# Splitting the next layer's W_v and W_o in pieces of 256 columns over 24 slots, and its q and k weights in three loads eight slots apart

## The chip, the cores and the metric

The kernel runs on one core of a Trainium2 chip. The metric is device microseconds of one execution, the median over several. An execution under the profiler gives the trace; it is one execution of its own and is timed for itself.

## The reference, cut to what matters

The input is x, 8 x 128 tokens of 256 features, and a context of the same tokens with 128 features. Two layers follow each other; each is a cross attention and an expert network, both on a normalized x and both added to x:

```python
x = x + _L0_xattn_ref(_layernorm(x), ctx, Wq, Wk, Wv, Wo, gq, gk)   # 16 heads of 128
x = x + _L0_ffn_ref(_layernorm(x), gate_weight, w_gate, w_up, w_down)  # 28 experts, 6 per token
x = x + _L1_xattn_ref(_layernorm(x), ctx, Wq, Wk, Wv, Wo, gq, gk)   # weights of its own
x = x + _L1_ffn_ref(_layernorm(x), ...)                             # 7 experts, 2 per token, and a shared one

# attention                                    # experts of layer 0
q = rmsnorm((h @ Wq), gq); k = rmsnorm((c @ Wk), gk)    h = silu(x @ wg) * (x @ wu)
out = softmax(q k^T / sqrt(D)) @ (c @ Wv)               y = y + w_tok[:, None] * (h @ wd)
return out @ Wo
```

## The kernel before, in words

One program runs on five engines that step through fixed orders of their own and meet at semaphores: PE multiplies, ACT and DVE read its results, POOL issues the indirect DMAs, SP the direct ones. Nothing reorders the work: what stands in front on an engine is done first.

Attention is computed with high and low parts: each weight is rounded to the format R (`wvH`, `woH`, ...), the remainder is kept beside it (`wvL`, `woL`, ...), and `mm3` (lines 246 to 248) makes three products of the two. So W_v and W_o of layer 1 have to be split before layer 1 begins: ACT casts the high part, DVE subtracts it from the raw weight. They lie in four groups (`NG`) of 512 columns of W_v and 1024 of W_o, and their products (`m_mul(1, g_)`) are the first work of layer 1 on PE.

Between the attention of layer 0 and that of layer 1 stands the stage that the change touches, the expert loop of layer 0 (`m0_pe`, `m0_act`, `m0_dve`, `m0_pool`, and the loop over `SLOTS` in the block of SP). The tokens' 6 x 1024 choices are sorted by expert into 75 slots of up to 128 rows. A slot goes through

- POOL: `gather_x` (L920) brings the 128 rows, several slots ahead,
- PE: `turn_x` (L1057) transposes them, ACT's `take_x` (L1127) copies them,
- PE: `gate_up` (L1067), ACT's `silu` (L1132), DVE's `mul` (L1277),
- PE: `turn_h` (L1075), DVE's `take_h` (L1282) copies hT,
- PE: `down` (L1084), ACT's `take_y` (L1138) scales and copies y, POOL's `scatter_y` (L930) stores it.

In each turn of the loop PE does `turn_h(s-1)`, `turn_x(s+1)`, `gate_up(s)`, `down(s-1)`; ACT does `take_x(s+1)`, `silu(s)`, `take_y(s-1)`; DVE does `take_h(s-1)`, `weigh(s+1)` (L1290, L1294), `mul(s)`. PE and SP load registers every `RUN` = 6 slots.

SP loads an expert's weights (608 KB, L1659) into one of four buffers as soon as the slot four earlier is done (`y_done`), and only where a new expert begins; otherwise the DMA is skipped by its condition. In order between these loads stand:

```python
VO_AT = {12: 0, 24: 1, 36: 2, 48: 3}          # slot: group
if s_ in VO_AT: vo_high_act(1, VO_AT[s_])     # end of ACT's turn: L393, L394
if s_ in VO_AT: vo_low(1, eng, VO_AT[s_], "wvo_l")   # end of DVE's turn: L398, L399
if s_ == max(VO_AT) + 6:                      # SP, slot 54
    sp.wait_ge(AT[1]["wvo_l"], NG)
    for part in range(3): load_q_k(1, part)
```

`vo_low` waits for the high part of the same group. The raw q and k weights (`wq_raw`, `wk_raw`) lie where the raw W_v and W_o of layer 1 lay, so `load_q_k(1, ...)` has to wait for the last subtraction. Its parts are 512 columns of W_q and W_k (512 and 256 KB), the next 512, and the last 1024 (1024 and 512 KB); part 2 waits until part 0 has landed, as both count on one semaphore.

Of the kernel before, what the change touches and what calls it, by code (L numbers as in the profile page):

```python
# [15 lines left out]
ALU = mybir.AluOpType  # L16
# [10 lines left out]
NG = HEADS // HG  # L27
# [9 lines left out]
TOK = TILES * P  # L37
NONE = 16384
RUN = 6
WB, XB, YBUF = 4, 4, 3  # L40
MAGIC = 12582912.0
E1, TOP1 = 7, 2
# [14 lines left out]
def f(ap):  # L57

    return ap.bitcast(FP32)


def program(nc, d):
    ctx = ExitStack()
    with ctx:
# [49 lines left out]
        WqH, WqL, WkH, WkL, woH, woL, wvH, wvL, MH, ML, xsH, xsL = ([None, None] for _ in range(12))  # L114
# [119 lines left out]
        AT = [{**U, **sems(f"at{k}", "wqk_in0 wqk_in1 wvo_in0 wvo_in1 wvo_h wvo_l mh ml m_mm wqk_h wq_l wk_l")} for k in range(2)]  # L234
# [146 lines left out]
        def wv_of(L, g_):  # L381
            return wv_raw[L][:, g_ * HG:(g_ + 1) * HG, :]

        def wo_of(L, g_):
            return wo_raw[L][:, g_ * HG:(g_ + 1) * HG, :]

        def vo_arrived(L, eng, g_):
            if g_ % 2 == 0:
                eng.wait_ge(AT[L][f"wvo_in{g_ // 2}"], 32)

        def vo_high_act(L, g_):
            vo_arrived(L, nc.scalar, g_)
            nc.scalar.copy(wvH[L][g_], wv_of(L, g_))  # L393
            nc.scalar.copy(woH[L][g_], wo_of(L, g_)).then_inc(AT[L]["wvo_h"], 1)  # L394

        def vo_low(L, eng, g_, done):
            eng.wait_ge(AT[L]["wvo_h"], g_ + 1)
            eng.tensor_tensor(wvL[L][g_], wv_of(L, g_), f(wvH[L][g_]), ALU.subtract)  # L398
            eng.tensor_tensor(woL[L][g_], wo_of(L, g_), f(woH[L][g_]), ALU.subtract).then_inc(AT[L][done], 1)  # L399

        def m_mul(L, g_):

            S, eng = AT[L], nc.tensor
            if L == 0:
                eng.wait_ge(S[("wvo_l2", "wvo_l")[g_ % 2]], g_ // 2 + 1)
            else:
                eng.wait_ge(S["wvo_l"], g_ + 1)
            if L == 0 and g_ == 2:
                eng.wait_ge(LN["l"], TILES)
            if L == 0 and g_ == 3:  # L410
                eng.wait_ge(S["ml"], 2)
            if L and g_ == 0:
                eng.wait_ge(M0s["hT"], SLOTS)
            if L and g_ == 1:
                eng.wait_ge(M0s["xT"], SLOTS)
            if L and g_ == 2:
                eng.wait_ge(M0s["y_cp"], SLOTS)
            if L and g_ == 3:
                eng.wait_ge(S["ml"], 4)
            for i in range(HG):  # L420
                last = mm3(eng, ps[:, M_BANKS[L][g_][i // 2], (i % 2) * DIM:(i % 2 + 1) * DIM], wvH[L][g_][:, i, :], wvL[L][g_][:, i, :],
                           woH[L][g_][:, i, :], woL[L][g_][:, i, :], True, True)
                if i % 2:
                    last.then_inc(S["m_mm"], 1)
# [602 lines left out]
        def m0_pe():  # L1027
# [67 lines left out]
            for s_ in range(SLOTS + 1):  # L1095
# [6 lines left out]
                if s_:  # L1102
                    down(s_ - 1)
                if s_ % RUN == 0 and s_ + 1 < SLOTS:
                    buffers(s_ + 1, min(RUN, SLOTS - s_ - 1))

# [9 lines left out]
                    last = nc.scalar.activation(hotS[t % 2][:, k, :], hot_f[t % 2][:, k, :], ACT.Copy, scale=value[:, t, k:k + 1])  # L1116
                last.then_inc(S["hot"], 1)

        VO_AT = {12: 0, 24: 1, 36: 2, 48: 3}

        def m0_act():
            S, eng = M0s, nc.scalar

            def take_x(s_):
                eng.wait_ge(S["x_tr"], s_ + 1)
                wait(eng, S["gu_done"], s_ - 1)
                nc.scalar.copy(xT_f[s_ % 2], ps[:, XTB[s_ % 2], 0:DIM].rearrange("p (c n) -> p c n", c=CH)).then_inc(S["xT"], 1)  # L1127

            def silu(s_):
                eng.wait_ge(S["gu_done"], s_ + 1)  # L1130
                wait(eng, S["mul"], s_ - 1)
                nc.scalar.activation(sg_f[s_ % 2], ps[:, G0B[s_ % 2], 0:M0], ACT.Silu).then_inc(S["silu"], 1)  # L1132

            def take_y(s_):
                eng.wait_ge(S["y_done"], s_ + 1)
                wait(eng, y_out[s_ % YBUF], 16 * (s_ // YBUF))
                eng.wait_ge(S["w_sum"], s_ + 1)
                nc.scalar.activation(y_f[s_ % YBUF], ps[:, Y0B[s_ % 2], 0:DIM], ACT.Copy,  # L1138
                                     scale=w_sum[:, s_ % 4:s_ % 4 + 1]).then_inc(S["y_cp"], 1)

            take_x(0)
            for s_ in range(SLOTS + 1):
                if s_ + 1 < SLOTS:
                    take_x(s_ + 1)
                if s_ < SLOTS:
                    silu(s_)
                if s_:
                    take_y(s_ - 1)
                if s_ in VO_AT:
                    vo_high_act(1, VO_AT[s_])  # L1150

        def m0_gate_dve():

# [117 lines left out]
        def m0_dve():  # L1271
            S, eng = M0s, nc.vector

            def mul(s_):
                eng.wait_ge(S["silu"], s_ + 1)
                wait(eng, S["h_tr"], s_ - 1)
                nc.vector.tensor_tensor(h_f[s_ % 2], ps[:, G0B[s_ % 2], M0:PAIR], sg_f[s_ % 2], ALU.mult).then_inc(S["mul"], 1)  # L1277

            def take_h(s_):
                eng.wait_ge(S["h_tr"], s_ + 1)  # L1280
                wait(eng, S["y_done"], s_ - 1)
                nc.vector.tensor_copy(hT_f[s_ % 2][0:HALFM], ps[0:HALFM, HTB[s_ % 2], 0:2 * P].rearrange(  # L1282
                    "p (c n) -> p c n", c=2)).then_inc(S["hT"], 1)

            def weigh(s_):
                eng.wait_ge(x_in0[s_ % XB], 16 * (s_ // XB + 1))
                if s_ == 0:
                    eng.wait_ge(S["e_row"], 6)
                wait(eng, S["w_sum"], s_ - 1)
                nc.vector.scalar_tensor_tensor(w_mul[:, s_ % 2, :], row0[:, 0:E0], e_all[:, s_:s_ + 1], x_slot[s_ % XB][:, DIM:XROW],  # L1290
                                               ALU.is_equal, ALU.mult).then_inc(S["w_mul"], 1)
                eng.wait_ge(S["w_mul"], s_ + 1)
                wait(eng, S["y_cp"], s_ - 3)
                nc.vector.tensor_reduce(w_sum[:, s_ % 4:s_ % 4 + 1], w_mul[:, s_ % 2, :], AX.X, ALU.add).then_inc(S["w_sum"], 1)  # L1294

            weigh(0)
            for s_ in range(SLOTS + 1):
                if 0 <= s_ - 1:
                    take_h(s_ - 1)
                if s_ + 1 < SLOTS:  # L1300
                    weigh(s_ + 1)
                if s_ < SLOTS:
                    mul(s_)
                if s_ in VO_AT:
                    vo_low(1, eng, VO_AT[s_], "wvo_l")


        U1, Z1, D1, G1, B1 = 0, 2, 4, 6, 7
# [277 lines left out]
        def _(sp):  # L1586
# [13 lines left out]
            def load_q_k(L, part):  # L1600

                c_ = (slice(0, UNIT), slice(UNIT, 2 * UNIT), slice(2 * UNIT, INNER))[part]
                done = AT[L][f"wqk_in{part % 2}"]
                if part == 2:
                    sp.wait_ge(done, 32)
                sp.dma_start(wq_raw[:, :, c_], by_row(d[f"wq{L}"], CH)[:, :, c_]).then_inc(done, 16)
                sp.dma_start(wk_raw[:, c_], d[f"wk{L}"][:, c_]).then_inc(done, 16)
# [38 lines left out]
            for s_ in range(SLOTS):  # L1646
                if s_ % RUN == 0:
                    if s_:
                        sp.wait_ge(M0s["e_row"], 5)
                    count = min(RUN, SLOTS - s_)  # L1650
                    e_ = held(mybir.EngineType.SP, 0, s_, count, E0 - 1)
                    if s_ == 0:
                        sp.dma_start(w_slot[:, 0:1, :], d["w0"][bass.ds(e_[0], 1)].rearrange("e p n -> p e n")).then_inc(w_in[0], 16)
                        sp.wait_ge(M0s["e_row"], 5)
                    new = held(mybir.EngineType.SP, 1, s_, count, 1)
                    at = held(mybir.EngineType.SP, 2, s_, count, WB - 1)
                if s_:
                    wait(sp, M0s["y_done"], s_ - WB + 1)
                    sp.dma_start(w_slot[:, bass.ds(at[s_ % RUN], 1), :], d["w0"][bass.ds(e_[s_ % RUN], 1)].rearrange("e p n -> p e n"),  # L1659
                                 cond=new[s_ % RUN] > 0).then_inc(w_in[s_ % WB], 16)  # L1660
                if s_ == 0:
                    sp.wait_ge(M0s["cw"], 1)
                    sp.dma_start(xs_d[:, DIM:XROW].rearrange("(t p) n -> p t n", p=P), cw).then_inc(M0s["cw_out"], 16)
                if s_ == max(VO_AT) + 6:
                    sp.wait_ge(AT[1]["wvo_l"], NG)
                    for part in range(3):
                        load_q_k(1, part)
            for i in range(YBUF):
                sp.wait_ge(y_out[i], 16 * len(range(i, SLOTS, YBUF)))
            for t in range(TILES):  # L1670
# [150 lines left out]
```

## Time and profile before

| | us |
|---|---|
| median of 3 runs (lowest, highest) | 938.28 (937.49, 939.97) |
| the profiled execution | 947.95 |
| its span | 945.4 |
| PE busy in the span | 834.5 (88%) |
| DVE, ACT, POOL busy | 601.0, 578.9, 542.0 |

The chain of work that ended last, followed back from the last instruction, is by engine 63% PE, 12% DVE, 7% POOL and 5% ACT. The expert loop of layer 0 runs from about 300 to 536 us of the span. Rows of the timeline give the start, the length, the engine, the line and the operation, with the number of merged instructions behind the x; in brackets is how long the engine had stood idle and what ended that. The profiled execution is 1% longer than the runs without a profile.

### The profile page before, as it was taken

What the parts mean: (1) busy time and instruction counts of PE and PEld (TensorE: products, weight loads), DVE (VectorE), ACT (ScalarE), POOL (GpSimd) and SP (SyncE); (2) the same over time, 40 slices, a digit from 0 to 9 for tenths busy, and PEclk for the clock granted to TensorE, in tenths of its full rate; (3) what the DMA queues carried; (4) which work ended last, traced back from release to release, by engine and by line L of the source; (5) the groups of instructions that cost most, each with busy time, mean ns of one, the idle gap of its engine ahead of it and who ended that gap; (6) DMA issues with size and microseconds to landing.
All of it is one profiled execution on the core that took longest, in us unless ns stands there. A gap on an engine that the chain in (4) does not pass through costs nothing.

```text
span 945.4 us, 16401 instructions
## 1 busy us (share of the span) xinstructions
PE 834.5 (88%) x4830; PEld 696.5 (74%) x4830; DVE 601.0 (64%) x1333; ACT 578.9 (61%) x1462; POOL 542.0 (57%) x578
## 2 busy tenths in 40 slices
PE   3799999999726988889879858999999997999997
PEld 3679999998624666666556647888888986788886
DVE  6867777777374444243424466888888764677765
ACT  4888888887224444244424458888888861655552
POOL 4776666766102667567647457667676656355530
PEclk9999999999955999799989969999999998999999
DMA  9230000000012445455540131111001001011001
GB/s 310 74 109 7 2 7 8 7 7 7 6 38 57 161 149 182 158 182 186 198 161 10 35 100 34 35 34 34 2 2 67 1 1 46 22 59 42 33 0 44
DMA packets 33488, 61.88 MB, mean 65 GB/s; under 512 B 7398, under 2 KB 22780, under 8 KB 33408
## 3 DMA queue, kind: packets, MB, share of 16 engines
q1 hardware_dynamic: 26208, 47.61, 15.2%
q0 software_dynamic: 7200, 13.31, 4.3%
q8 instruction: 38, 0.62, 0.3%
q14 instruction: 42, 0.34, 0.1%
HBM read 84.93 MB, written 12.04 MB: 103 GB/s over the span
## 4 chain that ended last, share of the span: by engine, by line
PE 63%; DVE 12%; POOL 7%; issue 7%; ACT 5%; DMA 4%; SPq 2%; DVEq 0%; POOLq 0%; ACTq 0%
PE ps L246 12%; PE ps L248 11%; PE ps L247 11%; PE ps L1067 8%; PE ps L1084 6%; PE ps L515 4%; POOL small_sb L786 3%; PE ps L1075 2%; PE ps L565 2%; DMA F_sb<-w 2%; PE ps L529 2%; PE ps L524 1%; PE ps L1057 1%; SPq L911 1%; ACT F_sb L620 1%
## 5 line engine op out<-in xcount | busy, mean ns | idle before, releaser
L246 PE MATMUL ps<-R_sb 128*128 128x256 f32 (+1 forms) x808 | 289.4, 358 | 24.1 <-DVE R_sb L726 5.0
L247 PE MATMUL ps<-R_sb 128*128 128x256 f32 (+1 forms) x808 | 276.0, 342 | 0.0
L248 PE MATMUL ps<-R_sb 128*128 128x256 f32 (+1 forms) x808 | 275.9, 341 | 0.0
L246 PEld LDWEIGHTS ps<-R_sb 128*128 128x128 f32 x808 | 157.3, 195 | 41.0 <-issue 14.1
L248 PEld LDWEIGHTS ps<-R_sb 128*128 128x128 f32 x808 | 157.1, 194 | 17.2
L247 PEld LDWEIGHTS ps<-R_sb 128*128 128x128 f32 x808 | 158.0, 196 | 11.2
L786 POOL TENSOR_TENSOR small_sb<-small_sb 128x8 f32<-128x8 f32 x64 | 105.3, 1645 | 78.5 <-DVE small_sb L703 78.3
L620 ACT ACTIVATE F_sb<-ps,small_sb 128x128 f32<-128x128 f32 x256 | 114.4, 464 | 32.4 <-POOL small_sb L780 31.2
L1067 PE MATMUL ps<-F_sb 128*128 (+1 forms) x300 | 110.5, 494 | 10.0 <-DMA F_sb<-w 10.0
L920 POOL DMA_INDIRECT F_sb<-xs,x_row_sb x75 | 77.1, 1027 | 65.8 <-DVE y_row_sb L1269 32.0
L930 POOL DMA_INDIRECT yt<-F_sb,y_row_sb x75 | 76.0, 1014 | 53.9 <-DVE small_sb L1290 25.7
L1084 PE MATMUL ps<-F_sb 88*128 (+1 forms) x300 | 81.8, 396 | 9.7 <-DVE F_sb L1282 9.7
L1084 PEld LDWEIGHTS ps<-F_sb 88*128 88x128 f32 x300 | 59.5, 200 | 33.2 <-issue 14.7
L1277 DVE TENSOR_TENSOR F_sb<-ps,F_sb 128x176 f32<-128x176 f32 x75 | 25.6, 341 | 89.9 <-ACT F_sb L1132 89.9
L1067 PEld LDWEIGHTS ps<-F_sb 128*128 128x128 f32 x300 | 55.0, 204 | 29.4 <-issue 14.9
L515 PEld LDWEIGHTS ps<-F_sb 128*128 128x128 f32 x512 | 67.0, 192 | 9.0 <-issue 4.0
L788 POOL TENSOR_TENSOR F_sb<-F_sb,small_sb 128x512 f32<-128x512 f32 x64 | 69.2, 1082 | 5.0
L805 POOL TENSOR_TENSOR F_sb<-F_sb,small_sb 128x512 f32<-128x512 f32 x64 | 67.4, 1053 | 7.4 <-DVE small_sb L721 7.4
L1132 ACT ACTIVATE F_sb<-ps 128x176 f32<-128x176 f32 x75 | 23.8, 318 | 76.5 <-PE ps L1067 76.5
L515 PE MATMUL ps<-F_sb 128*128 128x128 f32 x512 | 68.1, 276 | 2.8 <-ACT F_sb L620 2.7
L1138 ACT ACTIVATE F_sb<-ps,small_sb 128x256 f32<-128x256 f32 x75 | 35.5, 473 | 56.0 <-PE ps L1084 56.0
L257 POOL TENSOR_TENSOR R_sb<-F_sb,small_sb 128x512 fp32r<-128x512 f32 x24 | 32.2, 1341 | 55.9 <-PE ps L248 38.7
(218 smaller groups left out, 1655.2 us busy)
## 6 DMA issues: line engine op xcount, KB each, us to landing
F_sb<-w SPq DMA_DIRECT2D x75, 608.0 KB
F_sb<-w SPq DMA_DIRECT2D x8, 770.0 KB, 4.3
F_sb<-yt SPq DMA_DIRECT2D x8, 768.0 KB, 4.5
F_sb<-wo SPq DMA_DIRECT2D x4, 1024.0 KB, 8.8
F_sb<-wvT SPq DMA_DIRECT2D x4, 512.0 KB, 6.6
F_sb<-wq SPq DMA_DIRECT2D x4, 512.0 KB, 8.6
F_sb<-wq SPq DMA_DIRECT2D x2, 1024.0 KB, 7.2
F_sb<-xs,x_row_sb POOLq DMA_INDIRECT x75, 3.0
```

The costliest lines, as they stand in the source:

```text
L246: nc.tensor.matmul(out, lH, rH, start=start, stop=False, skip_group_check=True)
L247: nc.tensor.matmul(out, lH, rL, start=False, stop=False, skip_group_check=True)
L248: return nc.tensor.matmul(out, lL, rH, start=False, stop=stop, skip_group_check=True)
L515: last = nc.tensor.matmul(heads(SB)[:, i, :], qT[:, i, :], kT[:, i, :], start=True, stop=True, skip_group_check=True)
L620: last = nc.scalar.activation(probs[par][:, i, :], heads(SB)[:, i, :], ACT.Exp, bias=nbias[:, ug, i:i + 1], scale=rms[:, ug, i:i + 1], acc ...
L786: nc.gpsimd.tensor_tensor(rms[:, ug, :], ms[:, ug, :], m_half, ALU.pow).then_inc(S["rms"], 1)
L788: nc.gpsimd.tensor_tensor(k_tok[par], k_tok[par], per_head(rms[:, ug, HG:2 * HG]), ALU.mult).then_inc(S["k_sc"], 1)
L805: nc.gpsimd.tensor_tensor(probs[par], probs[par], per_head(rinv[:, ug, :]), ALU.mult).then_inc(S["p_norm"], 1)
L920: eng.indirect_dma_start(out=x_slot[s_ % XB], out_offset=None, in_=xs_d[:, :], in_offset=bass.IndirectOffsetOnAxis(ap=x_row[:, s_:s_ + 1], ...
L930: eng.indirect_dma_start(out=yt_d[:, :], out_offset=bass.IndirectOffsetOnAxis(ap=y_row[:, s_:s_ + 1], axis=0), in_=y_f[s_ % YBUF], in_offs ...
L1067: last = nc.tensor.matmul(ps[:, G0B[s_ % 2], 0:PAIR], xT_f[s_ % 2][:, ch, :], wide, start=ch == 0, stop=ch == CH - 1, skip_group_check=True)
L1084: last = nc.tensor.matmul(ps[:, Y0B[s_ % 2], 0:DIM], hT_f[s_ % 2][0:HALFM, c_, :], wide, start=c_ == 0, stop=c_ == 1, skip_group_check=True)
```

## The change

The four splits of a whole group go. In each of the slots 4 to 27 ACT now casts one piece of 256 columns at the end of its turn and DVE subtracts it at the end of its own: two pieces of a group's W_v, four of its W_o, six per group. The semaphores count pieces, and `m_mul(1, g_)` waits for `PIECES * (g_ + 1)`. SP issues part 0 of the q and k weights at slot 34, part 1 at slot 42, part 2 at slot 50.

```diff
+QK_AT = {34: 0, 42: 1, 50: 2}
...
-                eng.wait_ge(S["wvo_l"], g_ + 1)
+                eng.wait_ge(S["wvo_l"], PIECES * (g_ + 1))
...
-        VO_AT = {12: 0, 24: 1, 36: 2, 48: 3}
+        VO_FROM, PIECES = 4, 6
+
+        def vo_piece(s_):
+
+            n = s_ - VO_FROM
+            if not 0 <= n < NG * PIECES:
+                return None
+            g_, i = n // PIECES, n % PIECES
+            if i < 2:
+                h = slice(2 * i, 2 * i + 2)
+                return g_, i, wvH[1][g_][:, h, :], wvL[1][g_][:, h, :], wv_of(1, g_)[:, h, :]
+            h = slice(i - 2, i - 1)
+            return g_, i, woH[1][g_][:, h, :], woL[1][g_][:, h, :], wo_of(1, g_)[:, h, :]
...
-                if s_ in VO_AT:
-                    vo_high_act(1, VO_AT[s_])
+                piece = vo_piece(s_)
+                if piece:
+                    g_, i, high, low, raw = piece
+                    if i == 0:
+                        vo_arrived(1, nc.scalar, g_)
+                    nc.scalar.copy(high, raw).then_inc(AT[1]["wvo_h"], 1)
...
-                if s_ in VO_AT:
-                    vo_low(1, eng, VO_AT[s_], "wvo_l")
+                piece = vo_piece(s_)
+                if piece:
+                    g_, i, high, low, raw = piece
+                    eng.wait_ge(AT[1]["wvo_h"], g_ * PIECES + i + 1)
+                    nc.vector.tensor_tensor(low, raw, f(high), ALU.subtract).then_inc(AT[1]["wvo_l"], 1)
...
-                if s_ == max(VO_AT) + 6:
-                    sp.wait_ge(AT[1]["wvo_l"], NG)
-                    for part in range(3):
-                        load_q_k(1, part)
+                if s_ in QK_AT:
+                    sp.wait_ge(AT[1]["wvo_l"], NG * PIECES)
+                    load_q_k(1, QK_AT[s_])
```

DVE around slot 12 before: line, operation, output and inputs, shape. L1277 is `mul(12)`, L1282 `take_h(12)`, L1294 the end of `weigh(13)`.

```order
L1294 TENSOR_REDUCE small_sb<-small_sb 128x1
L1277 TENSOR_TENSOR F_sb<-ps,F_sb 128x176
L398 TENSOR_TENSOR R_sb<-F_sb,R_sb 128x512
L399 TENSOR_TENSOR R_sb<-F_sb,R_sb 128x1024
L1282 COPY F_sb<-ps 88x256
```

The same place after, where the lines are 17 further on: L1294 is `mul`, L1299 `take_h`, L1307 and L1311 are `weigh`, and L1325 is the piece.

```order
L1294 TENSOR_TENSOR F_sb<-ps,F_sb 128x176
L1325 TENSOR_TENSOR R_sb<-F_sb,R_sb 128x256
L1299 COPY F_sb<-ps 88x256
L1307 SCALAR_TENSOR_TENSOR small_sb<-small_sb,F_sb 128x28
L1311 TENSOR_REDUCE small_sb<-small_sb 128x1
```

One subtraction of 256 columns stands ahead of `take_h` in each of 24 slots, in place of two of 512 and 1024 columns in each of four.

SP around slot 54 before. L1659 is the load of an expert, L1606 and L1607 are W_q and W_k, L911 are the registers.

```order
L911 TENSOR_LOAD e_row_sb x3
L1659 ISA x2
L1659 DMA F_sb<-w 128x1216
L1606 DMA F_sb<-wq 128x2x512
L1607 DMA F_sb<-wk 128x512
L1606 DMA F_sb<-wq 128x2x512
L1607 DMA F_sb<-wk 128x512
L1606 DMA F_sb<-wq 128x2x1024
L1607 DMA F_sb<-wk 128x1024
L1659 ISA x2
L1659 DMA F_sb<-w 128x1216
```

SP around slot 50 after. L1679 is the load of an expert, L1626 and L1627 are W_q and W_k.

```order
L1679 ISA x2
L1679 DMA F_sb<-w 128x1216
L1626 DMA F_sb<-wq 128x2x1024
L1627 DMA F_sb<-wk 128x1024
L1679 ISA x2
L1679 DMA F_sb<-w 128x1216
```

Part 2 alone stands behind slot 50's load; parts 0 and 1 stand in the same way behind those of slots 34 and 42.

## Rows read from the trace of the kernel before

**Rows 1.** The page, chain that ended last: share by engine.

```profile
PE 63%; DVE 12%; POOL 7%; issue 7%; ACT 5%; DMA 4%; SPq 2%; DVEq 0%; POOLq 0%; ACTq 0%
```

**Rows 2.** Windows: stretch, length, busy PE, PEld, DVE, ACT, POOL; clock, DMA share, GB/s.

```profile
322.00:338.00 16.00, 15.78 (x73) 10.88 (x72) 6.59 (x24) 6.97 (x18) 12.33 (x13) 1.00 0.55 192
...
451.00:462.00 11.00, 8.52 (x40) 5.69 (x39) 5.14 (x15) 4.81 (x12) 6.42 (x7) 1.00 0.49 174
```

**Rows 3.** Timeline of PE around splits: start, length, line, operation [idle before].

```profile
336.99 1.03 PE L1084 MATMUL ps<-F_sb 88*128 x4
338.27 0.39 PE L1075 MATMUL ps<-ident_sb,F_sb 128*88 128x128 f32 x2 [0.25 <-issue]
...
342.31 2.07 PE L1084 MATMUL ps<-F_sb 88*128 x4 [2.23 <-DVE F_sb L1282]
...
346.55 1.03 PE L1084 MATMUL ps<-F_sb 88*128 x4
...
372.83 1.03 PE L1084 MATMUL ps<-F_sb 88*128 x4
...
384.92 1.03 PE L1084 MATMUL ps<-F_sb 88*128 x4
...
450.31 1.03 PE L1084 MATMUL ps<-F_sb 88*128 x4
...
458.22 1.03 PE L1084 MATMUL ps<-F_sb 88*128 x4
```

**Rows 4.** Timeline of ACT at the split in slot 12.

```profile
338.06 0.47 ACT L1138 ACTIVATE F_sb<-ps,small_sb 128x256 f32<-128x256 f32 x1 [0.55 <-PE ps L1084]
338.43 0.61 ACT L393 CAST R_sb<-F_sb 128x512 fp32r<-128x512 f32 x1
338.94 1.04 ACT L394 CAST R_sb<-F_sb 128x1024 fp32r<-128x1024 f32 x1
```

**Rows 5.** Timeline of DVE at the same split.

```profile
340.01 0.69 DVE L398 TENSOR_TENSOR R_sb<-F_sb,R_sb 128x512 fp32r<-128x512 f32 x1 [2.13 <-ACT R_sb L394]
340.62 1.22 DVE L399 TENSOR_TENSOR R_sb<-F_sb,R_sb 128x1024 fp32r<-128x1024 f32 x1
```

**Rows 6.** Groups by line and shape, whole span: count, busy us, mean ns.

```profile
L602 ACT CAST R_sb<-R_sb 128x256 fp32r<-128x256 f32 x16 | 6.9, 434 | 0.0
...
L946 DVE TENSOR_TENSOR x_sb<-F_sb,x_sb 128x256 f32<-128x256 f32 x8 | 3.3, 414 | 0.0
```

**Rows 7.** Timeline of PE at slot 30 and from slot 52 to 58.

```profile
390.13 1.03 PE L1084 MATMUL ps<-F_sb 88*128 x4
...
401.06 1.03 PE L1084 MATMUL ps<-F_sb 88*128 x4
...
466.03 1.03 PE L1084 MATMUL ps<-F_sb 88*128 x4
...
473.82 1.45 PE L1067 MATMUL ps<-F_sb 128*128 x4 [2.75 <-DMA F_sb<-w]
...
482.95 2.71 PE L1067 MATMUL ps<-F_sb 128*128 x4 [3.66 <-DMA F_sb<-w]
...
492.34 1.03 PE L1084 MATMUL ps<-F_sb 88*128 x4
```

**Rows 8.** Chain that ended last, in order of time: start, length, what.

```profile
388.29 5.93 DMA F_sb<-w
...
429.62 3.58 DMA F_sb<-w
...
472.35 0.39 SPq L1606
...
474.47 8.34 DMA F_sb<-w
```

**Rows 9.** Windows around two loads, columns as in rows 2.

```profile
450.00:452.50 2.50, 2.38 (x12) 1.64 (x11) 0.34 (x1) 1.44 (x4) 1.92 (x2) 1.00 0.97 314
...
473.50:482.00 8.50, 5.47 (x24) 3.65 (x24) 2.20 (x8) 2.33 (x6) 5.65 (x6) 1.00 0.92 318
```

## The prediction

> **What bounds the kernel now.** I read the chain of work that ended last first: 63% of it is PE, with DVE and POOL behind [rows 1]. The change touches one stage only, the expert loop of layer 0 (some 300 to 536 us, 75 slots), so I next cut that stage into stretches. In an undisturbed stretch PE is busy 15.78 of 16.00 us at the full clock, 2.4 GHz; across one of the four splits it is busy 8.52 of 11.00 [rows 2]. So an ordinary slot is bound by PE and takes 2.61 us (slot 11's down product starts at 336.99 and the ACT rows repeat at this step), and what can be won is the time in which PE stands still.
>
> The timeline of PE gives that time, slot by slot, from the starts of the down products (L1084) [rows 3]. Slot 11 starts at 336.99 and slot 13 at 346.55: 9.56 us for two slots, so the split in slot 12 costs 9.56 - 2 x 2.61 = 4.34. From slot 23 to 26: 12.09 - 3 x 2.61 = 4.26. The split in slot 36 has the same pattern and the same 12.09, so 4.26 again. From slot 47 to 49: 7.91 - 5.22 = 2.69. The four splits cost **15.55 us**. What the reader is to see: in slot 12 PE waits 2.23 us for DVE's L1282, and its next four matmuls take 2.07 us instead of 1.03, so a part of the loss is PE at its low level, 1.2 GHz. Across slot 48's split the granted clock stayed at 1.00 [rows 2], hence the smaller 2.69.
>
> Why PE waits: ACT finishes slot 11's y (L1138, 338.06), then casts W_v and W_o of a whole group (L393, L394) [rows 4]. DVE stands in order behind that: it subtracts 512 and 1024 columns and is done with that at 341.84 [rows 5]; only then comes its copy of hT (L1282), which PE's down product of slot 12 needs.
>
> **The change, part by part.** *Splits removed.* -15.55. Slots 12, 24, 36 and 48 keep a hitch of 0.25 us ahead of their transposes, since PE loads registers every six slots [rows 3]: +1.0.
>
> *Pieces added.* 24 casts and 24 subtractions of 256 columns, one of each in slots 4 to 27, in the same place in the order. The cast takes 0.434 and the subtraction 0.414 (nearest rows: 128x256 to and from SBUF on the same engines) [rows 6]. ACT is busy 6.97 of 16.00 us in the undisturbed stretch [rows 2], so the cast alone delays nothing. DVE is the problem: the piece waits for the cast, the cast follows L1138, L1138 follows the down product of the slot before, and L1282 of this slot now stands behind the piece. That closes a ring, which I add up from rows: end of down to L1138 0.04 (338.02 to 338.06), to the cast's start 0.37, cast 0.434, hand-over to DVE 0.03 (339.98 to 340.01), subtraction 0.414, L1282 and the start of PE behind it 0.47 (from L399's end at 341.84 to 342.31), 1.03 for the product: 2.79 [rows 3 to 6]. PE's own ring is 2.61, so a piece slot costs 0.18. In slots 6, 12, 18 and 24 the hitch of 0.25 covers it. 20 x 0.18 = **+3.6**. Bounds: 0 if the ring closes under PE's; with the 512-column rows in its place (0.61 and 0.69) 0.63 a slot, 12.6 in all. I take 0.18, since the 256-column rows are the same shape and the same engines.
>
> The Trainium skill (VectorE: DVE Perf Modes, section "The TRN2 errata — SBUF-src ops pay a fixed extra latency per instruction") says that each instruction reading SBUF pays a fixed latency and advises tiles of 512 elements or more, which speaks against pieces of 256. The trace agrees on the fixed part: two casts of 256 take 0.87 us where one of 512 took 0.61. By that rule alone the pieces would cost 12 x 0.26 = 3.1 us of ACT, where the sum has 3.6 for a ring that both engines share.
>
> *q and k weights.* Before, all three parts are issued at slot 54. SP waits there for part 0 before it may issue part 2, at 472.35; the load that slot 57 needs goes out at 474.47 behind part 2's 1.5 MB and lands 8.34 us later, where a lone load lands after 3.58 [rows 8]. From slot 52 to 58 the down products take 26.31 us instead of 15.66: **-10.65** [rows 7]. Of this the 0.25 hitch of slot 54 stays.
>
> After, what is late next? A load is issued when the slot four earlier is done and wanted two slots (5.2 us) later, so with 3.58 it has 1.6 us to spare. Parts 0 and 1 are 768 KB each, 2.5 us of the queue at 318 GB/s and more, as gathers and scatters share that rate [rows 9]. If one of the two slots behind 34 or 42 brings an expert, its 1.6 us are used up and little more: 0.8 for both, with 0 and 7 as ends (slot 57's whole price: 10.65 less the hitch, slot 55's gap of 2.75 and a little for slot 54 [rows 7]). Part 2 is 1.5 MB. It is issued right behind slot 50's load, which runs from 450.0 to 452.5 at 314 GB/s [rows 9]. Before, 10.46 us passed from part 2's issue to slot 57's landing (472.35 to 482.81) [rows 8]; issued at 449.5, with between 0 and 3.0 us of slot 50's load still in front of it, it puts the next load, which I take to be slot 52's, at 460.0 to 463.0. Without slot 48's split slot 52 wants it at 459.6 (slot 47's product at 450.31, three slots, the product's 1.03 and 0.4 of transposes). So it is 0.4 to 3.4 us late. Slot 57's gap was 3.66 and was followed by matmuls of 2.71 us, at the low clock [rows 7]. I take 2.5: the middle, 1.9, and a little for the clock; ends 0 and 7. SP itself loses nothing: two issues of 0.4 to 0.8 us fit in its wait, and part 2's wait on part 0 is sixteen slots old. The wait for all 24 pieces at slot 34 is behind slot 27's piece by six slots, so it is free.
>
> *Slot 30.* PE waited there for a load that took 5.93 us instead of 3.58 [rows 8]; from slot 28 to 30 that cost 10.93 - 5.22 = 5.71 [rows 7]. The change doesn't touch it, but slots 26 and 27 now take 0.18 more each: if the load is as slow again, 0.6 is won; if it takes 3.58, 5.2. I take 0.6, since the only row of this load is the slow one.
>
> *Sum.* -15.55 + 1.0 + 3.6 - 10.65 + 0.25 + 0.8 + 2.5 - 0.6 = **-18.65**. The profiled execution took 947.95 (span 945.4): 929.3. The median of the runs without a profile is 938.28, 1% less, and the terms are waits inside one stage, so I carry them over whole: **919.6**. After the loop nothing changes: pieces and q, k weights are ready long before layer 1 asks for them.
>
> **Rivals.** *A: late expert loads take the splits' place.* The stalls also gave the loads time. If two more loads between slots 12 and 48 go as slot 30's did, 11.4 comes back: 931.0. Against it: an undisturbed stretch asks for 192 GB/s [rows 2] where the queue gave 318 [rows 9].
>
> *B: three collisions instead of one.* If each q and k part makes the load behind it as late as slot 57's, 3 x 7 = 21 stands where I have 3.3: -0.95, so 937.3. Against it: parts 0 and 1 are half the size, and SP is never held between parts.
>
> *C: nothing of a piece is hidden.* Cast, hand-over and subtraction lie in a row on PE's path: 0.43 + 0.03 + 0.41 = 0.87 a slot in 24 slots is 20.9 instead of 3.6: 936.9. For it: DVE and ACT each handle their part in order, and both ops stand ahead of L1282. Against it: 0.69 of the 0.87 us is slack that the rows show, since PE is busy 15.78 of 16.00 us in an undisturbed stretch and so doesn't wait for L1282 there [rows 2]. The Trainium skill's rule on the fixed latency (VectorE: DVE Perf Modes, the section named above) points to this side.
>
> *D: the low clock, the slower side.* Each piece leaves PE idle 0.18 of 2.79 us. If the clock falls to 1.2 GHz and stays there over slots 4 to 27, PE's ring takes up to twice its 2.61, as slot 12's product took 2.07 instead of 1.03 [rows 3]: 5.22, 2.43 more than 2.79. From 8 such slots on it eats the whole gain; with all 24 it is 58 us, 978. Against it: across slot 48's split the granted clock was 1.00 although PE was busy only 8.52 of 11.00 us [rows 2].
>
> **How the numbers follow.** Forecast 0.74, A 0.09, B 0.06, C 0.05, D 0.06. The forecast's own range: with pieces at 0, no late load behind q and k and slot 30 on time, -18.65 - 3.6 - 3.3 - 4.6 = -30, 908; with slot 52 at 7 and pieces at 0.4 a slot, -18.65 + 4.5 + 4.4 = -10, 928. I take 909 to 931, which takes in A: 0.83. B, C and D are left out. A difference under 0.3% (2.8 us) can't be told from no change: faster is forecast and A, 0.83; same is B and C, 0.11; slower is D, 0.06.
>
> **What would show it.** In the profile after, the starts of the down products should stand 2.79 us apart in slots 4 to 27 (2.61 refutes the ring, 3.48 is C), with PE's short waits ended by L1282's successor, and the granted clock at 1.00 there. No gap of 2 us ended by DVE should be left. Around slot 52 one wait for a load of about 2 us should stand, and none behind slots 34 and 42. The prediction is wrong if the loop, measured from slot 0's down product to slot 74's, is not some 19 us shorter, or if the time goes elsewhere than into these terms.

## The result, and the profile after

| | before, us | after, us |
|---|---|---|
| median of 20 runs (lowest, highest) | 938.48 (933.92, 943.80) | 929.41 (926.84, 935.88) |
| ratio of the times, 95% interval | | 0.9892 (0.9872 to 0.9911) |
| span of the profiled execution | 945.4 | 925.6 |
| expert loop, slot 0's to slot 74's down product | 225.9 | 207.7 |

The kernel is 1.1% faster: 9 us between the medians, 10 by the ratio. 919.6 was forecast with a range of 909 to 931. So the sign and the range held, and about half of the forecast gain did not come. The profiled execution of before, 947.95, lies above all 20 runs of before.

The page after, busy time and the chain by engine, beside [rows 1] and the table of before:

```profile
PE 825.5 (89%) x4830; PEld 686.6 (74%) x4830; DVE 602.8 (65%) x1349; ACT 578.5 (63%) x1478; POOL 542.3 (59%) x578
...
PE 63%; DVE 13%; issue 7%; POOL 7%; DMA 4%; ACT 4%; SPq 1%; DVEq 0%; POOLq 0%; ACTq 0%
```

Such shares tell almost nothing here: the change moved waits inside one stage. The timeline of PE through the piece slots tells more (start, length, line, operation, idle before in brackets). L1085 is `down`, L1076 and L1058 are the transposes, L1068 is `gate_up`:

```profile
317.18 1.12 PE L1085 MATMUL ps<-F_sb 88*128 x4
318.14 0.38 PE L1076 MATMUL ps<-ident_sb,F_sb 128*88 128x128 f32 x2
...
320.04 1.12 PE L1085 MATMUL ps<-F_sb 88*128 x4
321.86 0.39 PE L1076 MATMUL ps<-ident_sb,F_sb 128*88 128x128 f32 x2 [0.70 <-issue]
...
323.51 1.03 PE L1085 MATMUL ps<-F_sb 88*128 x4
...
326.27 1.13 PE L1085 MATMUL ps<-F_sb 88*128 x4
...
329.13 1.13 PE L1085 MATMUL ps<-F_sb 88*128 x4
```

An ordinary piece slot takes 2.86 us (317.18 to 320.04, 326.27 to 329.13) where the forecast had 2.79 and a slot without a piece takes 2.61. Slot 6, where PE loads registers, takes 3.47 by its starts: transposes begin 0.70 after the product before them has ended, where the same hitch was 0.25 in [rows 3].

ACT and DVE in the slot between 317.18 and 320.04 (L1151 is `take_y`, L1167 the cast, L1325 the subtraction, L1299 `take_h`), for [rows 4 to 6]:

```profile
318.34 0.47 ACT L1151 ACTIVATE F_sb<-ps,small_sb 128x256 f32<-128x256 f32 x1 [0.80 <-PE ps L1085]
318.71 0.39 ACT L1167 CAST R_sb<-F_sb 128x256 fp32r<-128x256 f32 x1
```

```profile
319.14 0.42 DVE L1325 TENSOR_TENSOR R_sb<-F_sb,R_sb 128x256 fp32r<-128x256 f32 x1 [1.23 <-ACT R_sb L1167]
319.48 0.41 DVE L1299 COPY F_sb<-ps 88x256 f32<-88x256 f32 x1
```

The reader is to see the ring of the prediction, link by link: product 1.12, 0.04 to `take_y`, 0.37 to the cast, 0.43 to DVE's start, 0.90 through subtraction and copy to the next product. The sum is 2.86.

Windows through the piece slots and around slot 52 (stretch, length, busy PE, PEld, DVE, ACT, POOL; clock, DMA share, GB/s), for [rows 2]:

```profile
322.00:345.00 23.00, 21.63 (x96) 14.21 (x95) 11.56 (x40) 10.28 (x30) 15.32 (x16) 1.00 0.49 162
345.00:365.00 20.00, 18.64 (x83) 12.07 (x82) 9.70 (x34) 9.51 (x28) 13.83 (x14) 1.00 0.52 167
...
440.00:456.00 16.00, 13.27 (x61) 8.96 (x60) 5.32 (x21) 5.44 (x16) 10.46 (x11) 1.00 0.85 290
```

The granted clock is 1.00, 2.4 GHz, over the whole stretch of pieces. PE's one large wait left is at slot 52, where [rows 7, 8] had the one at slot 57. The timeline of PE and the chain in order of time show it:

```profile
452.94 1.45 PE L1068 MATMUL ps<-F_sb 128*128 x4 [2.19 <-DMA F_sb<-w]
```

```profile
381.43 1.65 SPq L912
383.11 1.42 SPq L912
384.55 1.26 SPq L912
386.14 4.42 DMA F_sb<-w
...
398.55 5.60 DMA F_sb<-w
...
444.80 8.00 DMA F_sb<-w
```

The load of 386.14 is slot 30's: 4.42 us, where [rows 8] had 5.93. Three register loads of SP (L912) stand ahead of it, so it goes out 2.3 us after the product of slot 26, which frees its buffer, has ended (383.82). The load of 398.55 is slot 35's, behind part 0; the last one is slot 52's, behind part 2.

To see where the loop's time went, I take the time between the ends of two down products, less 2.605 us for each slot between them. What is left is time lost in that stretch. PE multiplies `gate_up(s)` ahead of `down(s-1)`, so slot 30's load, when it is late, shows ahead of slot 29's down product:

| slots | before, forecast's trace | before, three more traces | after, three traces | forecast for after |
|---|---|---|---|---|
| 3 to 28: splits 12 and 24, then the pieces | 9.2 | 7.5, 7.8, 7.9 | 8.6, 8.6, 8.6 | 4.6 |
| 28 to 30: slot 30's load | 5.7 | 1.0, 0.9, 1.2 | 1.2, 1.6, 0.6 | 5.1 |
| 33 to 35: slot 35's load, after the change behind part 0 | 0.0 | 0.0, 0.1, 0.0 | 0.6, 0.1, 1.3 | 0.8 with part 1 |
| 40 to 42: slot 42's load, ahead of part 1 | 0.6 | 1.0, 0.7, 0.8 | 0.7, 0.7, 1.0 | 0.6 |
| 42 to 46: after the change behind part 1 | 0.0 | 0.0, 0.1, 0.0 | 0.1, 0.3, 0.1 | with part 0 |
| 35 to 38, 47 to 49: splits 36 and 48 | 7.0 | 7.1, 7.0, 7.0 | 0.6, 0.5, 0.3 | 0.5 |
| 50 to 52: behind part 2 | 0.0 | 0.0, 0.0, 0.0 | 3.0, 1.9, 1.8 | 2.5 |
| 52 to 58: all three parts | 10.7 | 10.9, 11.1, 8.2 | 0.2, 0.2, 0.3 | 0.3 |
| whole loop | 225.9 | 220.2, 220.4, 218.0 | 207.7, 206.5, 206.4 | 207.2 |

The last column carries the forecast's terms on the column of the trace that it was read from. Its loop, 207.2, is the measured one within 0.9 us. But it is so by two errors that cancel: the pieces cost 4.0 more, and slot 30's load came earlier, with 0.6 to 1.6 lost instead of 5.1.

### The profile page after: what moved, and what is told of

Same layout as the page of the kernel before. It is cut to its first block, busy times and chain, and to the rows that moved or that the text cites. A ratio compares the mean times of both kernels' runs of the same rounds, so it can differ in the third digit from the quotient of the medians.

```text
span 925.6 us, 16434 instructions
## 1 busy us (share of the span) xinstructions
PE 825.5 (89%) x4830; PEld 686.6 (74%) x4830; DVE 602.8 (65%) x1349; ACT 578.5 (63%) x1478; POOL 542.3 (59%) x578
## 4 chain that ended last, share of the span: by engine, by line
PE 63%; DVE 13%; issue 7%; POOL 7%; DMA 4%; ACT 4%; SPq 1%; DVEq 0%; POOLq 0%; ACTq 0%
PE ps L247 12%; PE ps L249 11%; PE ps L248 11%; PE ps L1068 9%; PE ps L1085 7%; PE ps L516 4%; POOL small_sb L787 3%; DMA F_sb<-w 2%; PE ps L1076 2%; PE ps L566 2%; PE ps L530 2%; PE ps L525 2%; PE ps L1058 1%; DVE small_sb L700 1%; ACT F_sb L621 1%
## 5 line engine op out<-in xcount | busy, mean ns | idle before, releaser
L1068 PE MATMUL ps<-F_sb 128*128 (+1 forms) x300 | 103.5, 468 | 3.9 <-DMA F_sb<-w 3.9
L931 POOL DMA_INDIRECT yt<-F_sb,y_row_sb x75 | 76.0, 1013 | 43.2 <-issue 18.2
L1085 PE MATMUL ps<-F_sb 88*128 (+1 forms) x300 | 79.2, 386 | 2.3 <-DVE F_sb L1299 0.8
L1085 PEld LDWEIGHTS ps<-F_sb 88*128 88x128 f32 x300 | 55.2, 189 | 29.2 <-issue 13.7
L516 PEld LDWEIGHTS ps<-F_sb 128*128 128x128 f32 x512 | 66.3, 191 | 9.7 <-issue 4.9
L1068 PEld LDWEIGHTS ps<-F_sb 128*128 128x128 f32 x300 | 51.6, 192 | 21.3 <-issue 5.3
L1151 ACT ACTIVATE F_sb<-ps,small_sb 128x256 f32<-128x256 f32 x75 | 35.5, 473 | 50.5 <-PE ps L1085 48.4
L1294 DVE TENSOR_TENSOR F_sb<-ps,F_sb 128x176 f32<-128x176 f32 x75 | 25.6, 341 | 62.6 <-ACT F_sb L1145 61.8
L689 DVE TENSOR_REDUCE small_sb<-ps 128x4 f32<-128x512 f32 x64 | 43.9, 685 | 28.7 <-PE ps L516 19.8
```

What stands on the lines that cost most here:

```text
L516: last = nc.tensor.matmul(heads(SB)[:, i, :], qT[:, i, :], kT[:, i, :], start=True, stop=True, skip_group_check=True)
L931: eng.indirect_dma_start(out=yt_d[:, :], out_offset=bass.IndirectOffsetOnAxis(ap=y_row[:, s_:s_ + 1], axis=0), in_=y_f[s_ % YBUF], in_offs ...
L1068: last = nc.tensor.matmul(ps[:, G0B[s_ % 2], 0:PAIR], xT_f[s_ % 2][:, ch, :], wide, start=ch == 0, stop=ch == CH - 1, skip_group_check=True)
L1085: last = nc.tensor.matmul(ps[:, Y0B[s_ % 2], 0:DIM], hT_f[s_ % 2][0:HALFM, c_, :], wide, start=c_ == 0, stop=c_ == 1, skip_group_check=True)
```

## The experiments

**The kernel before again, three times.** No edit. This is for the question whether the trace read for the prediction was typical.

> The kernel before, unchanged, for a second trace of it. The one read for the prediction took 947.95 us, 9.5 more than the median of 20 runs, and the gain between the two traces (18.2 us in the expert loop, 19.9 in all) is twice the gain between the medians (9 to 10). Theory 1, the waits for expert loads vary from run to run: the time is near 938, the four splits cost 15.5 us again, and what is gone is in the waits for loads at slot 30 (5.7 us in the trace read) and slots 54 to 57 (10.6 us). Theory 2, the loop is the same every time and the excess lies elsewhere: the loop from the first down product to the last takes 225.9 us again and the rest of the kernel is some 9 us shorter.

> The kernel before, unchanged, a third trace. Theory: a split costs 2.70 us where the granted clock stays at full and 4.3 where it falls to the low level behind it, which in 12 splits seen so far happened 7 times; slot 30 costs 1.0 to 1.3 (5.7 in the trace read for the prediction was a draw of its own). So the four splits lie between 10.8 and 17.5 and the loop between 216 and 224 us, most likely 220.

> The kernel before, unchanged, a fourth trace. Each split costs 2.7 us, or 4.3 where the clock falls behind it, and slot 30 some 1.0: the loop lies between 217 and 224 us. A loop near 218 would close the gap to the medians from this side, 220 leaves it to draws outside the loop.

Measured: 938.09, 941.75 and 938.95 us. The third column of the table is from these traces. In none of them is slot 30's load as slow as in the first: its chain rows are 3.93, 3.96 and 4.30 us, and 0.9 to 1.2 us are lost there. The splits come in two sizes. Windows of the first two around the four splits (columns as above), from slot 12's to slot 48's:

```profile
336.00:350.00 14.00, 11.63 (x47) 7.95 (x46) 6.34 (x19) 5.11 (x14) 7.71 (x9) 0.88 0.47 154
370.00:386.00 16.00, 13.54 (x63) 9.13 (x61) 7.40 (x23) 7.04 (x17) 10.53 (x11) 1.00 0.49 159
403.00:420.00 17.00, 14.52 (x68) 10.01 (x67) 7.90 (x25) 7.76 (x19) 11.27 (x11) 1.00 0.51 158
445.00:458.00 13.00, 13.00 (x55) 9.16 (x55) 4.63 (x17) 4.82 (x13) 8.19 (x8) 0.87 0.45 151
```

```profile
336.00:350.00 14.00, 11.77 (x48) 7.95 (x47) 6.19 (x19) 5.09 (x13) 7.64 (x9) 0.88 0.48 154
370.00:386.00 16.00, 13.52 (x63) 9.22 (x62) 7.14 (x22) 7.19 (x18) 10.36 (x11) 1.00 0.48 159
403.00:420.00 17.00, 14.58 (x60) 10.08 (x60) 6.79 (x21) 7.04 (x17) 9.86 (x11) 0.90 0.43 137
445.00:458.00 13.00, 11.49 (x53) 8.13 (x54) 6.36 (x21) 4.63 (x13) 8.19 (x8) 1.00 0.46 155
```

Over the prediction's stretches (slots 11 to 13, 23 to 26, 35 to 38, 47 to 49) the costs in the first are 4.38, 2.70, 2.70 and 4.38; in the second 4.38, 2.70, 4.27 and 2.70. A split costs 2.7 where the clock stays at 1.00 and 4.3 to 4.4 where part of its stretch is at 1.2 GHz, and which of the four that is changes from run to run. The trace read for the prediction had three dear ones and a late load in slot 30: 5 to 8 us more in the loop than these three. The first expectation's theory 1 held for slot 30 and not for slots 52 to 58, which lose 10.9 in the second trace and 10.7 in the first; and of the 9.1 us between the first two traces 3.3 lie outside the loop, for which no cause was found.

**The pieces alone**, the q and k weights all at slot 54 as before.

```diff
-                if s_ in QK_AT:
+                if s_ == 54:
...
-                    load_q_k(1, QK_AT[s_])
+                    for part in range(3):
+                        load_q_k(1, part)
```

> The kernel after with all three q and k parts back at slot 54 (they still wait for the last of the 24 pieces). By the trace after, a piece slot costs 0.25 us and a slot with register loads more, about 8 us over slots 4 to 27, where the four splits cost 15.5: theory 1 (the gain of the medians is mostly this part) expects 7 to 8 us less than before, some 931. The forecast's terms (-15.55 + 1.0 + 3.6 - 0.6) expect 11.5 less, some 927. If the pieces bring nothing, it is 938.

Measured: 934.61, ratio 0.9947 (0.9921 to 0.9973). From slot 3 to 28 it loses 9.0, at slots 36 and 48 0.6 together, from 52 to 58 11.9. By the ratio the pieces bring 5.0 us (2.5 to 7.4) of 938.02, by the medians 3.4, where the forecast's terms for them add up to 10.95; both expected gains, 7 to 8 and 11.5, lie above the interval or at its end. The profiled execution, 938.76, is the slowest of the twelve runs, so its 11.9 is a high value.

**The q and k weights alone**, with the four whole splits, parts at slots 54, 62 and 70.

```diff
+QK_AT = {54: 0, 62: 1, 70: 2}
...
-                if s_ == max(VO_AT) + 6:
+                if s_ in QK_AT:
...
-                    for part in range(3):
-                        load_q_k(1, part)
+                    load_q_k(1, QK_AT[s_])
```

> The kernel before with its four whole splits; only the q and k parts are moved apart, to slots 54, 62 and 70, so that parts 1 and 2 are issued where few or no expert loads are left. The forecast's term (10.65 us for slots 52 to 58) expects some 9 to 10 us less than before, 929. Theory 1 (that stall was larger in the trace that was read than it is on average) expects 2 to 5 us less, 934 to 936.

Measured: 932.55, ratio 0.9947 (0.9921 to 0.9973). From 52 to 58 only 0.5 is lost, so the wait is gone. But the forecast's term expected 9 to 10 us less, and the ratio gives 5.0 (2.5 to 7.4), the medians 5.5. The loop of this trace, 212.2, is 7.3 shorter than the mean of the three of before; what lies outside the loop took 721.0, where those three have 716.2 to 718.9, and why is open. As far as these intervals tell the two halves add up: by the ratios 0.53% and 0.53% beside 1.08% for both, by the medians 3.4 and 5.5 beside 9.1. Part 1 in this kernel shows a cost that the forecast did not think of. It goes out at 477.92, and 1.1 us are lost from slot 60 to 62. The chain there:

```profile
477.70 6.49 DMA F_sb<-xs,x_row_sb
...
484.23 0.44 PE ps L1058 x2
```

Not an expert's load but the gather of a slot's rows is late: 6.49 us, where the median of this run's gathers from 300 to 540 us is 3.9.

**The subtraction behind take_h.** After, with DVE's subtraction of a slot's piece moved to the next turn, behind `take_h` and `weigh` and ahead of `mul`. The same instructions, another order.

```diff
-                if s_ < SLOTS:
-                    mul(s_)
-                piece = vo_piece(s_)
+                piece = vo_piece(s_ - 1)
                 if piece:
                     ...
+                if s_ < SLOTS:
+                    mul(s_)
```

> The kernel after with one thing moved: DVE subtracts a slot's piece one turn later, behind the copy of hT and the weighing of the next turn, and not ahead of that copy. If the ring (down product, L1151, cast, subtraction, copy of hT, down product) is what makes a piece slot 2.86 us long, slots 4 to 27 go back to 2.61, and slots 6, 12, 18, 24 to 2.9: some 7 us less than the kernel after, 922. If the cost lies in ACT's cast or in anything else that a piece brings, the slots stay at 2.8 or more and the time at 929.

Measured: 923.97, ratio 0.9843 (0.9805 to 0.9882); the loop takes 200.8. From 3 to 28 it loses 1.1 instead of 8.6. PE and DVE in the same slots (L1323 is now the subtraction):

```profile
320.85 1.03 PE L1085 MATMUL ps<-F_sb 88*128 x4
...
323.46 1.03 PE L1085 MATMUL ps<-F_sb 88*128 x4
...
326.07 1.03 PE L1085 MATMUL ps<-F_sb 88*128 x4
```

```profile
319.65 0.42 DVE L1299 COPY F_sb<-ps 88x256 f32<-88x256 f32 x1 [0.51 <-PE ps L1076]
319.99 0.23 DVE L1307 SCALAR_TENSOR_TENSOR small_sb<-small_sb,F_sb 128x28 f32<-128x28 f32 x1
320.26 0.18 DVE L1311 TENSOR_REDUCE small_sb<-small_sb 128x1 f32<-128x28 f32 x1
320.36 0.41 DVE L1323 TENSOR_TENSOR R_sb<-F_sb,R_sb 128x256 fp32r<-128x256 f32 x1
321.40 0.34 DVE L1294 TENSOR_TENSOR F_sb<-ps,F_sb 128x176 f32<-128x176 f32 x1 [0.63 <-ACT F_sb L1145]
```

The slots are 2.61 apart, the product is back at 1.03, and `take_h` now waits for PE instead of PE for it. The subtraction lies in slack that was there all along. So the ring is shown: the order alone opens it. The same run shows that the larger hitch belongs to it: the slots with register loads are back at 2.79 to 2.88, from 3.37 to 3.62, and nearly all of the 1.1 is in these four. The time was expected at 922. That the runs are faster than those of after by 5.4 between the medians is less sure than the trace: the two intervals just overlap (0.9872 to 0.9882), and the profiled execution, 918.94, is the fastest of the six.

**Pieces of 512 columns**, twelve of them in slots 4 to 15.

```diff
-        VO_FROM, PIECES = 4, 6
+        VO_FROM, PIECES = 4, 3
...
-            if i < 2:
-                h = slice(2 * i, 2 * i + 2)
-                return g_, i, wvH[1][g_][:, h, :], wvL[1][g_][:, h, :], wv_of(1, g_)[:, h, :]
-            h = slice(i - 2, i - 1)
+            if i < 1:
+                return g_, i, wvH[1][g_], wvL[1][g_], wv_of(1, g_)
+            h = slice(2 * i - 2, 2 * i)
```

> The kernel after with pieces of 512 columns in 12 slots (4 to 15) in place of 256 in 24, at the same place in the order of ACT and DVE. The ring theory: a slot's ring grows by what the larger cast and subtraction take more (0.61 for 0.40 and 0.69 for 0.43), from 2.86 to about 3.34, so an ordinary slot costs 0.73 and the stretch from slot 3 to 28 some 10 to 11 us over 2.605 a slot, where the kernel after has 8.6. The rule that fewer, larger pieces pay the fixed part less often expects less than 8.6, some 6 to 7.

Measured: 927.42 in one run, the loop 207.0, the same as after within what its traces differ by. PE's products (L1298 is `take_h` here):

```profile
329.06 1.12 PE L1085 MATMUL ps<-F_sb 88*128 x4 [0.47 <-DVE F_sb L1298]
...
332.39 1.13 PE L1085 MATMUL ps<-F_sb 88*128 x4 [0.59 <-DVE F_sb L1298]
```

The ring is 3.33 long, with 3.34 expected. From 3 to 28 the twelve pieces lose 9.7, the twenty-four lost 8.6. So the rule of the Trainium skill (VectorE: DVE Perf Modes, section "The TRN2 errata — SBUF-src ops pay a fixed extra latency per instruction"), which the prediction weighed and which advises tiles of 512 elements or more, does not show as a gain here. The rows suggest why: a small piece brings 0.85 us of cast, hand-over and subtraction and costs 0.25, a large one 1.33 and costs 0.73, so that 0.6 is hidden in each slot either way, and small pieces use that 24 times, large ones 12 times.

**Part 2 later**, at slot 62, on the version behind `take_h`.

```diff
-QK_AT = {34: 0, 42: 1, 50: 2}
+QK_AT = {34: 0, 42: 1, 62: 2}
```

> The kernel of the run behind_take_h with part 2 of the q and k weights at slot 62 in place of slot 50, behind the last load of an expert. If slot 52's late load behind part 2 is what slots 50 to 58 still cost there (4.0 us), that goes to 0.3, and 1 to 2 us come back at slots 61 to 64, where a part delays the gather of x: 2 us less than behind_take_h, some 922. If it is not the collision, the time stays at 924.

Measured: 919.96, ratio 0.9814 (0.9784 to 0.9845). Nothing is lost at slot 52 any more (3.7 in the version behind `take_h`), but 3.2 from slot 60 to 62, and 1.2 more from 40 to 42 than there. The chain at the new place:

```profile
464.83 6.02 DMA yt<-F_sb,y_row_sb
470.86 0.03 ACTq L1150
```

Here a slot's scatter waits, which ACT needs before it may overwrite the tile. The median of this run's scatters from 300 to 540 us is 2.6. In these two traces the 1.5 MB cost about the same at both places; only what is late behind them changes. The loop is not shorter than in the version behind `take_h` (202.1 and 200.8). The medians differ by 4.0, but the intervals of the two versions overlap.

**Four parts of 768 KB**, at slots 34, 42, 50 and 58, on the version behind `take_h`.

```diff
-QK_AT = {34: 0, 42: 1, 50: 2}
+QK_AT = {34: 0, 42: 1, 50: 2, 58: 3}
...
-                c_ = (slice(0, UNIT), slice(UNIT, 2 * UNIT), slice(2 * UNIT, INNER))[part]
+                c_ = slice(part * UNIT, (part + 1) * UNIT) if L or part < 2 else slice(2 * UNIT, INNER)
...
```

> The kernel of the run behind_take_h with part 2 halved: four equal parts of 768 KB at slots 34, 42, 50 and 58. Parts 0 and 1 cost 0.1 to 0.6 us there, so the last two should too: slots 50 to 58 from 4.0 to 0.5, the loop from 200.8 to some 197.5, the time 3 us less than behind_take_h, some 921. If slot 52's load is late because any part stands in front of it, and not because of its size, 4.0 stays and another such wait stands at slot 60.

Measured: 918.85, ratio 0.9811 (0.9778 to 0.9843), with the shortest loop, 199.2, where 197.5 was expected. Its interval lies under that of after. It overlaps those of part 2 later and of the version behind `take_h`, so the runs don't show which of the three is the fastest. Slot 52 still loses 1.5:

```profile
437.48 6.56 DMA F_sb<-w
444.04 0.14 issue
```

Half the bytes, and the load behind them takes 6.56 us instead of the 7.21 in the version behind `take_h`. The three traces of after have 8.00, 6.89 and 6.84 for it, so one trace does not show that halving the part is what shortened it. With no part behind slot 50 (part 2 later) nothing is lost at slot 52.

**The kernel after again, twice.** No edit.

> The kernel after, unchanged, a second trace. The medians differ by 9 to 10 us, two later traces of before have a loop of 220.2 and 220.4 us and the trace after one of 207.7, which would be 12.5. Theory 1, the change is confined to the loop, and what lies outside it (718 us, between 715 and 721 in the traces so far) differs by draws of the granted clock: the loop is 207 to 209 again, the rest anywhere between 715 and 721. Theory 2, the loop of after varies as that of before does, and the trace after was a lucky draw: the loop is 209 to 212.

> The kernel after, unchanged, a third trace; the same as for after_again: theory 1 a loop of 207 to 209 and a rest between 715 and 721 us, theory 2 a loop of 209 to 212.

Measured: 928.05 and 925.99 us; their traces are in the fourth column of the table. The pieces lose 8.60 and 8.57 as against 8.61, so this loss is not a draw. The loops, 206.5 and 206.4, lie just under theory 1's 207 to 209, and the rest, 719.8 and 717.2, within its 715 to 721.

## Why the prediction was half right

**The number.** The gain came out at 9 to 10 us in place of 18.65. The range held by luck: its own end was 928, and it reached to 931 only to take in rival A, which did not happen. What failed first is the step "the terms are waits inside one stage, so I carry them over whole". The terms were read from an execution of 947.95 and taken off a median of 938.28. But the 9.7 us between the two were partly in the terms. That trace had a late load in slot 30 (5.7, otherwise 0.9 to 1.2) and three dear splits of four (others had two). Taken off its own time, 947.95 - 18.65 = 929.3, the forecast lies on the measured 929.4, but by the two errors that cancel. The three loops after are 18.2 to 19.5 us shorter than the one in the trace of the prediction, as forecast, but only 10.3 to 14.0 shorter than those in the three later traces.

**Splits, -15.55 + 1.0: the time was right for one trace, 1.5 too high for the others.** In the other three traces the four cost 14.2, 14.1 and 14.1. All of it went, as forecast; no 2-us gap ended by DVE is left. That part of a split's price is the low clock was read rightly; that this part is a draw was not.

**Pieces, +3.6: the mechanism was right, the size was not.** The ring closes, link by link, but two of its steps missed. The first is "1.03 for the product": in these slots PE's product takes 1.12, its first matmul 478 ns instead of 381. With that and small gains elsewhere the ring is 2.86, so 20 slots cost 5.1. The second is "the hitch of 0.25 covers it" in slots 6, 12, 18 and 24: it covers nothing and grows. These slots take 3.37 to 3.62, 3.5 together above 2.605 each, where the forecast had 1.0. In all 8.6 instead of 4.6, as much as the two splits that stood in this stretch (7.5 to 7.9). So the change to pieces gains only where no piece stands, at slots 36 and 48.

ACT's casts took 394 ns on average, and ACT was idle before each `take_y`. What was lost hung on the place in DVE's order: the run with the subtraction moved loses 1.1 with the same instructions. By the rule of the Trainium skill (VectorE: DVE Perf Modes, the section named above) the prediction had put the price at ACT's 3.1 us, an estimate that neither of the two runs bears out (8.6 and 1.1).

**q and k, -10.65 + 0.25 + 0.8 + 2.5: right in the traces, smaller in the runs.** Slots 52 to 58 lose 0.2 to 0.3 instead of 8.2 to 11.1. Behind part 2 slot 52's load costs 1.8 to 3.0, with 2.5 forecast. Behind part 0 slot 35's load costs 0.1 to 1.3, with almost nothing before; behind part 1 only 0.1 to 0.3 are lost; 0.8 was forecast for both. Slot 42's load, which goes out ahead of part 1, costs as much before as after. The place, the engine and the queue were the forecast ones. But the runs with this half alone gained 5.0 (2.5 to 7.4), where the loop of its trace is 7.3 shorter; why the runs show less stays open.

**Slot 30, -0.6: wrong, a draw.** "The only row of this load is the slow one" is true of one trace. The change has no part in it. The step "with 3.58 it has 1.6 us to spare" misses something too. In all four traces of before and all three of after the loads of slots 30 and 42 go out 2.0 to 2.5 us after their buffer is free, behind SP's register loads; those of slots 35, 44 and 52 go out after 0.32. So, the one slow load aside, 0.6 to 1.6 us are lost at slot 30, and 0.6 to 1.0 at slot 42, with loads of 3.6 to 4.6 us.

**The rivals.** A, late loads in the splits' place: its time, 931.0, is nearer to the result than the forecast's own, but by chance, as no load between slots 12 and 48 loses more than 1.6 in the three traces. B, three collisions: one only. C, nothing hidden: 0.25 a slot, not 0.87. D, the low clock: 1.00 throughout.

**Open.** The three traces after have a span 12.2 us shorter than the three later ones of before (means 925.2 and 937.4), the medians of the runs without a profile differ by 9.1, and the ratio's interval allows 8.4 to 12.0. The profiled executions themselves, 928.02, 928.05 and 925.99 after and 938.09, 941.75 and 938.95 before, lie on average 2.1 under the one median and 1.1 above the other; the last of after is below all 20 runs. So the traces may well show somewhat more gain than the runs have. Three traces each don't settle whether the rest is chance. Why the register loads' hitch grows when PE has waited for `take_h` was not tried by itself; shown is only that it shrinks again when that wait goes.

## What to carry to other kernels

Before subtracting a sum of waits from a median, compare the traced execution with the runs: if it is longer than all of them, some of the waits in it are its own. Where work is spread into small pieces, its place in an in-order engine's turn can matter more than its length: ahead of the copy that PE waits for, 0.42 us of DVE cost 0.25 a slot, and more where registers are loaded; behind it almost nothing. A bulk load in a queue of deadlines costs what the transfer behind it is late, gathers and scatters included; spreading three parts that stood in one place over several slots removed 8 to 11 us of waits from slots 52 to 58 and brought 2 to 4 elsewhere. Whether still smaller parts pay was not shown.

## What the hardware showed that was not expected

- A wait of PE of some 2.3 us is followed by the low clock in some cases and not in others, with the same code: 9 of the 16 splits in the four traces of before were dear. The wait's length does not tell them apart: 2.22 to 2.42 us in the dear ones, 2.24 to 2.36 in the others. The first split, in slot 12, was dear in all of them.
- A slot with PE's register loads is 0.2 to 0.3 us longer than 2.61 where PE doesn't wait for `take_h`, and 0.8 to 1.0 longer among the piece slots, which are themselves 0.25 longer.
- SP's register loads held back the weights of slots 30 and 42, which stand behind them: they went out 2.0 to 2.5 us after their buffer was free, those of slots 35, 44 and 52 after 0.32.
- Indirect transfers of POOL's queue were slow beside bulk loads of SP's queue: a gather took 6.49 us beside 768 KB, a scatter 6.02 beside 1.5 MB, against medians of 3.9 and 2.6 in the same runs. These are one case each; that the bulk load is the cause is likely and not shown.
